# Ten gate and up groups of the first two intermediate tiles evicted by ScalarE and summed by GpSimd

### What is the reference?

```python
# x: 2048 tokens x 1024; I = 3584; scales for each group of 128 inputs
Wg = dequant(gate_q, gate_s)   # W[o, i] = q[o, i] * s[o, i // 128]
Wu = dequant(up_q, up_s)
Wd = dequant(down_q, down_s)
gate_score = jax.nn.silu(jnp.einsum('bsh,ih->bsi', x, Wg))
intermediate = gate_score * jnp.einsum('bsh,ih->bsi', x, Wu)
return jnp.einsum('bsi,hi->bsh', intermediate, Wd)
```

### What was edited?

In tile 0 the units 4, 5, 10, 11, 20, 21, 26 and 27, and in tile 1 the units 8 and 9, are evicted by ScalarE, with their scale, into `down_tmp` or into `spare_b`, a view of the part of `h_parts` that is not in use yet. GpSimd adds the two spare values of a half tile together (tile 0) and then adds them to the gate or up sum when VectorE's last addition to it is made. Silu, the product with up, and the first two uses of `down_tmp` wait for these additions.

```diff
@@ -203,6 +203,9 @@
         gu_done = sem("gu_done")
         gu_first = sem("gu_first")
         gu_added = sem("gu_added")
+        spare_out = sem("spare_out")
+        spare_sum = sem("spare_sum")
+        spare_added = sem("spare_added")
         silu_done = sem("silu_done")
         h_done = sem("h_done")
         h_hi = sem("h_hi")
@@ -405,10 +408,20 @@
             before = (0, 32)[t] if isinstance(t, int) and t < 2 else 36 * t - 6
             return before + sum(in_use(t, n) for n in range(slot + 1))
 
+        SPARE = ((4, 5, 10, 11, 20, 21, 26, 27), (8, 9))
+
+        def by_spare(t, kind, unit):
+
+            return kind == "gu" and isinstance(t, int) and t < 2 and unit in SPARE[t]
+
+        def spares_made(t, unit):
+
+            return t * len(SPARE[0]) + SPARE[t].index(unit) + 1
+
         def adds_made(t, slot):
 
-            before = (0, 28)[t] if isinstance(t, int) and t < 2 else 32 * t - 6
-            return before + sum(in_use(t, n) and not is_first(n) for n in range(slot + 1))
+            before = (0, 20)[t] if isinstance(t, int) and t < 2 else 32 * t - 16
+            return before + sum(in_use(t, n) and not is_first(n) and not by_spare(t, *SLOTS[n]) for n in range(slot + 1))
 
         def has_prev(t):
             return not (isinstance(t, int) and t == 0)
@@ -458,6 +471,8 @@
             return gu_t[:, mat, :, :].rearrange("p k o -> p (k o)")
 
         h_flat = h_parts.rearrange("p a b c d -> p (a b c d)")
+
+        spare_b = h_flat[:, 4 * HALF:8 * HALF].bitcast(F32).rearrange("p (a n) -> p a n", a=2)
 
         def h_part(t, half, part):
             return h_flat[:, bass.ds((t % 2) * (4 * HALF) + (half * 2 + part) * HALF, HALF)]
@@ -640,6 +655,8 @@
                 if is_first(before):
                     unit = SLOTS[before][1]
                     pe.wait_ge(gu_first, tile_of * 4 + (2 * (unit // 16) + unit % 2 + 1))
+                elif by_spare(tile_of, *SLOTS[before]):
+                    pe.wait_ge(spare_out, spares_made(tile_of, SLOTS[before][1]))
                 else:
                     pe.wait_ge(gu_added, adds_made(tile_of, before))
 
@@ -923,7 +940,25 @@
                 run(acc_of[:, half, :], gu_pair(GU_SLOT[16 * mat + half] % 3), ACT.Copy,
                     scale=scale[:, :, :].rearrange("p t k -> p (t k)")[:, bass.ds(t * KT, 1)]).then_inc(gu_first, 1)
 
+            def spare_copy(t, idx):
+
+                mat, g, half = idx // 16, idx // 2 % 8, idx % 2
+                act.wait_ge(gu_done, units_made(t, GU_SLOT[idx]))
+                if g == 5:
+                    dst = spare_b
+                    if mat == UP:
+                        act.wait_ge(spare_sum, half + 1)
+                else:
+                    dst = down_tmp
+                    if mat == UP or t:
+                        act.wait_ge(spare_added, 2 * (mat + 2 * t - 1) + half + 1)
+                scale = gate_scale if mat == GATE else up_scale
+                run(dst[:, half, :], gu_pair(GU_SLOT[idx] % 3), ACT.Copy, scale=scale[:, t, g:g + 1])\
+                    .then_inc(spare_out, 1)
+
             def silu(t, half):
+                if isinstance(t, int) and t < 2:
+                    act.wait_ge(spare_added, 4 * t + half + 1)
                 act.wait_ge(gu_added, adds_made(t, GU_SLOT[14 + half]))
 
                 wait_pos(act, h_lo, t * 2 + (half - 1))
@@ -943,6 +978,8 @@
                     scale = down_scale[:, :, :].rearrange("p h t -> p (h t)")[:, bass.ds(t + (d % 8) * NI, 1)]
 
                 act.wait_ge(down_added, n + 1)
+                if isinstance(n, int) and n < 2:
+                    act.wait_ge(spare_added, 6)
                 buffer = (n if isinstance(n, int) else slow_rank(d)) % 2
                 for c in range(2):
                     act.wait_ge(down_done, 2 * n + (c + 1))
@@ -954,6 +991,8 @@
                 for idx in range(32):
                     if idx in (0, 1, 16, 17):
                         first_group(t, idx // 16, idx % 2)
+                    if by_spare(t, "gu", idx):
+                        spare_copy(t, idx)
                     for back, d in downs(t, idx):
                         if not by_dve(d):
                             down_copy(t - back, d, 12 * (t - back) + slow_rank(d))
@@ -1123,7 +1162,10 @@
                 if g == 1:
                     dve.wait_ge(gu_first, t * 4 + (2 * mat + half + 1))
                 else:
-                    dve.wait_ge(gu_added, adds_made(t, GU_SLOT[idx - 2]))
+                    prev = idx - 2
+                    if by_spare(t, "gu", prev):
+                        prev -= 2
+                    dve.wait_ge(gu_added, adds_made(t, GU_SLOT[prev]))
                 v.scalar_tensor_tensor(
                     out=acc_of[:, half, :], in0=gu_pair(slot % 3),
                     scalar=scale[:, :, :].rearrange("p t k -> p (t k)")[:, bass.ds(t * KT + g, 1)],
@@ -1153,7 +1195,7 @@
 
             def tile(t):
                 for idx in range(32):
-                    if idx // 2 % 8:
+                    if idx // 2 % 8 and not by_spare(t, "gu", idx):
                         add_group(t, idx)
                     for back, d in downs(t, idx):
                         if by_dve(d):
@@ -1240,7 +1282,25 @@
             def hidden(t, half):
                 pool.wait_ge(silu_done, t * 2 + (half + 1))
                 pool.wait_ge(gu_added, adds_made(t, GU_SLOT[30 + half]))
+                if isinstance(t, int) and t == 0:
+                    pool.wait_ge(spare_added, 2 + half + 1)
                 g.tensor_tensor(h_sb[:, half, :], h_sb[:, half, :], u_acc[:, half, :], ALU.mult).then_inc(h_done, 1)
+
+            def spare_total(mat, half):
+
+                pool.wait_ge(spare_out, 4 * mat + 2 + half + 1)
+                g.tensor_tensor(down_tmp[:, half, :], down_tmp[:, half, :], spare_b[:, half, :], ALU.add)\
+                    .then_inc(spare_sum, 1)
+
+            def spare_add(t, mat, half):
+                if t:
+                    pool.wait_ge(spare_out, len(SPARE[0]) + half + 1)
+                else:
+                    pool.wait_ge(spare_sum, 2 * mat + half + 1)
+                pool.wait_ge(gu_added, adds_made(t, GU_SLOT[16 * mat + 14 + half]))
+                acc_of = g_acc if mat == GATE else u_acc
+                g.tensor_tensor(acc_of[:, half, :], acc_of[:, half, :], down_tmp[:, half, :], ALU.add)\
+                    .then_inc(spare_added, 1)
 
             def hidden_lo(t, half):
                 pool.wait_ge(h_hi, t * 2 + (half + 1))
@@ -1252,6 +1312,12 @@
                     for back, d in downs(t, idx):
                         if not by_dve(d):
                             add_down(12 * (t - back) + slow_rank(d), d // 8, d % 8)
+                    if not has_prev(t) and idx in (11, 27):
+                        for half in range(2):
+                            spare_total(idx // 16, half)
+                    if isinstance(t, int) and (t, idx) in ((0, 15), (0, 31), (1, 15)):
+                        for half in range(2):
+                            spare_add(t, idx // 16, half)
                     if idx in POOL_AT and has_prev(t):
                         kind, half = POOL_AT[idx]
                         if kind == "h":
```

### Where does the old version spend its time?

One profiled execution on the slowest core, in us unless ns is written; L12 is line 12 of the kernel. 1 busy time (PEld: TensorE's weight loads), 2 busy tenths in 40 slices (PEclk: granted clock), 3 DMA queues, 4 the chain that ended last, 5 costly groups with the idle time before them and its releaser, 6 DMA issues. The chain is left out here.

```text
span 2072.5 us, 35869 instructions
## 1 busy us (share of the span) xinstructions
PE 1997.5 (96%) x10380; PEld 952.7 (46%) x10380; DVE 1561.4 (75%) x1552; ACT 1232.2 (59%) x1988; POOL 1348.1 (65%) x769
## 2 busy tenths in 40 slices
PE   9999999999998999899999999999999999999986
PEld 5555554554554444334444444444444444444434
DVE  6566667667664300699999999999999999999996
ACT  5577777777774311246666666666665666666652
POOL 1455645545553000069888988888888888898885
PEclk9999999999998999999999999999999999999998
DMA  9576676766767372122122112212221212221226
GB/s 271 133 176 167 157 175 159 164 171 154 173 166 185 92 245 76 32 60 51 46 66 66 46 51 61 71 46 51 53 78 46 51 46 73 58 51 46 63 86 247
DMA packets 397931, 217.95 MB, mean 105 GB/s; under 512 B 335427, under 2 KB 372291, under 8 KB 395846
## 3 DMA queue, kind: packets, MB, share of 16 engines
q1 hardware_dynamic: 397894, 217.46, 39.8%
HBM read 94.73 MB, written 41.94 MB: 66 GB/s over the span
## 5 line engine op out<-in xcount | busy, mean ns | idle before, releaser
L1237 POOL TENSOR_TENSOR acc<-acc,lower 128x1024 f32<-128x1024 f32 x327 | 770.4, 2365 | 162.3 <-ACT lower L950 162.2
L655 PE MATMUL banks<-xt,lower 128*128 128x512 f16 x3584 | 857.1, 379 | 13.5 <-DVE lower L1127 8.7
L950 ACT ACTIVATE lower<-banks,down_scale 128x512 f32<-128x512 f32 x654 | 414.4, 684 | 381.4 <-PE banks L680 295.9
L1127 DVE SCALAR_TENSOR_TENSOR lower<-banks,gate_scale,lower 128x1024 f32<-128x1024 f32 x392 | 479.0, 1278 | 143.4 <-PE banks L655 142.4
L655 PEld LDWEIGHTS banks<-xt,lower 128*128 128x128 f16 x3584 | 343.4, 98 | 458.2 <-DVE lower L1127 74.2
L505 PE MATMUL banks<-wt,xt_tile 128*128 128x512 f16 x2304 | 527.9, 379 | 0.0
L1127 DVE SCALAR_TENSOR_TENSOR lower<-banks,up_scale,lower 128x1024 f32<-128x1024 f32 x392 | 479.2, 1278 | 26.6 <-PE banks L655 23.6
L680 PE MATMUL banks<-lower 128*128 (+1 forms) x1792 | 462.3, 382 | 12.0 <-DVE acc L1180 11.8
L1199 POOL TENSOR_TENSOR stacks<-unit,stacks 128x512 f16<-128x512 f32 x192 | 246.8, 1309 | 295.1 <-ACT stacks L779 295.1
L505 PEld LDWEIGHTS banks<-wt,xt_tile 128*128 (+1 forms) x2304 | 218.4, 98 | 229.9 <-issue 1.1
L680 PEld LDWEIGHTS banks<-lower 128*128 (+1 forms) x1792 | 172.5, 98 | 230.7 <-issue 13.0
(11 more groups left out here) (64 smaller groups left out, 1228.5 us busy)
## 6 DMA issues: line engine op xcount, KB each, us to landing
v_scratch<-stacks SPq DMA_DIRECT2D x16, 1024.0 KB, 3.9
lower<-in_L_ffn_gate_q_dram SPq DMA_DIRECT2D x28, 512.0 KB, 3.6
lower<-in_L_ffn_up_q_dram SPq DMA_DIRECT2D x28, 512.0 KB, 4.4
lower<-in_L_ffn_down_q_dram SPq DMA_DIRECT2D x28, 512.0 KB, 3.9
x_tile<-in_L_attn_x_dram SPq DMA_DIRECT2D x16, 512.0 KB, 3.5
xt_scratch<-xt_tile SPq DMA_DIRECT2D x16, 512.0 KB, 2.9
ctx_scratch<-ctx_parts SPq DMA_DIRECT2D x64, 128.0 KB, 2.1
lower<-ctx_scratch SPq DMA_DIRECT2D x4, 2048.0 KB, 8.8
```

The source lines that it names most:

```text
L655: last = mm(psum[:, 2 * (slot % 3) + c, :], gu_t[:, mat, g, :], xt[:, (2 * half + c) * CT:(2 * half + c + 1) * CT, part, g, :], start=(par ...
L950: run(down_tmp[:, buffer, c * BANK:(c + 1) * BANK], psum[:, 6 + c, :], ACT.Copy, scale=scale)\
L1127: v.scalar_tensor_tensor(out=acc_of[:, half, :], in0=gu_pair(slot % 3), scalar=scale[:, :, :].rearrange("p t k -> p (t k)")[:, bass.ds(t * ...
L1237: g.tensor_tensor(acc[:, half, ho, :], acc[:, half, ho, :], down_tmp[:, buffer, :], ALU.add).then_inc(down_added, 1)
```

### What were the times without the change?

| | |
|---|---|
| median of 3 runs | 2074.03 us |
| profiled execution, its own time | 2074.31 us |
| its span in the trace | 2072.5 us |
| TensorE (PE) matmul busy | 1997.5 us, 96% |
| VectorE (DVE) busy | 1561.4 us, 75% |
| ScalarE (ACT) busy | 1232.2 us, 59% |
| GpSimd (POOL) busy | 1348.1 us, 65% |
| mean granted TensorE clock | 0.991 of full speed (2.4 GHz) |

### Faster or slower?

About level: a run takes 0.21% less time than it did.

The kernel with the change takes 2069.86 us (median of 14 runs, 2067.29 to 2071.57) against 2074.03 us (14 runs, 2072.8 to 2076.79). The ratio is 0.9979 with a 95% interval of 0.997 to 0.9987: 4.2 us or 0.21% faster, with an interval of about 2.7 to 6.2 us. So it is faster, but whether it is by more or less than 0.2% the runs can't say.

A forecast was written before the change was run, and what follows sets the result against it. The prediction took VectorE's additions to set the pace where the change acts, with bank waits cutting the gain. Gains of 1.4 + 0.9 + 1.1 = 3.4 us gave 2070.7 us, range 2068.9 to 2072.5 us.

The forecast's parts named there:

- VectorE bounds the stretch: Where the change acts: VectorE sets the pace, an addition every 1.20 us, 18.81 us per half; TensorE needs only 13.8 us.
- A unit holds its pair until it is evicted, and the unused down slots make some wait for the unit two before: Tile 0's gate half: groups wait for banks, VectorE idles about 3.3 of 4.8 us spared; ends about 1.4 us earlier.
- In the up half silu stands ahead of the spare copies, and waits for GpSimd: Tile 0's up half: silu, its 1.28 us table load and a 2.35 us GpSimd addition limit the gain to 0.9 us.
- Tile 1's gate half gives 1.1 us: Tile 1's gate half, with two additions taken off VectorE: a gain of about 1.1 us.
- GpSimd's additions are off the path, and the first down copy comes 0.8 us late without harm: Down products: GpSimd's additions finish long before; first slow down copy about 0.8 us late, before TensorE needs its banks.
- The sum, 3.4 us, stays to the end: Start of tile 1's up half comes 3.4 us earlier; TensorE has no idle time afterwards, so 2070.7 us in total.
- The way to a slower time, three waits for GpSimd that hold a pair each for 2.35 us: ScalarE, working in order: three waits lose 7.1 us against 3.4 gained, ending near 2077.7 us; chance of slower 0.07.

### Why the time fell by 4 us and not by more

The main cause: before, VectorE's additions set the pace of tile 0 and of tile 1's gate half, one each 1.20 us, while TensorE could have made a group in 0.86 us. The change takes ten of these additions, 12 us, off VectorE, and 3.77 us of them reach the end of the stage: the time from the first gate matmul to the first down matmul fell from 56.84 to 53.07 us. The rest went into new idle time of VectorE: behind each of the five pairs of groups that ScalarE evicts it stands idle for 1.13 to 2.36 us, 7.75 us together. With the pairs of banks handed out strictly in turn (the unused down slots no longer skip one), and the same ScalarE and GpSimd work, the stretch took 48.62 us and the kernel 2065.19 us. Whether ten groups taken off VectorE singly, and not two in a row, would leave less idle time was not tested.

Point by point:

- *VectorE bounds the stretch.* Right. With the pairs handed out strictly in turn and all additions left on VectorE, the rows of 14 additions stayed at 16.8 us and the stretch took 54.42 us; only with ten additions taken away as well did it go to 48.62 us.
- *A unit holds its pair until it is evicted, and the unused down slots make some wait for the unit two before, so that VectorE idles 3.3 of the 4.8 us it is spared in tile 0's gate half; gain 1.4 us.* Right: that half went from 18.81 to 17.32 us, 1.49 us. VectorE's rows of additions got 4.62 us shorter in it, and 2.00 + 1.13 = 3.13 us of new idle time came in. The Trainium skill (Perfetto Trace Analysis, Matmuls) says that matmul groups should rotate through different banks, so that an eviction overlaps the next group's matmuls. The trace agrees: where a unit got the pair of the unit two before, TensorE stood for 1.27 us until that pair was evicted, and with the three pairs taken strictly in turn these waits were gone and the stretch of the changed kernel was 4.45 us shorter.
- *In the up half silu stands ahead of the spare copies, and waits for GpSimd; gain only 0.9 us.* The order was right and the waiting wrong. Measured are 1.13 us. With silu moved behind the copies the half took 17.32 us in place of 17.68 us, so its place costs 0.36 us, where the forecast had 1.4 - 0.9 = 0.5 us for place and wait together. But silu never waited for GpSimd: it started 22.43 us after the first gate matmul with GpSimd's additions and without them, since GpSimd's addition was over near 860.65 and ScalarE's own copy only at 861.7. The step that failed is "silu itself now waits for a GpSimd addition", a wait that is in the code but is met before it is reached.
- *Tile 1's gate half gives 1.1 us.* Right: 16.83 to 15.66 us, 1.17 us.
- *GpSimd's additions are off the path, and the first down copy comes 0.8 us late without harm.* Right in effect: with the additions left out the stretch was 53.07 us, unchanged. There are ten of these additions, four partial and six final. The copy came 898.41 - 893.63 = 4.78 us after the first down matmul, where it came after 3.55 us before, so 1.2 us late and not 0.8 us; ScalarE waited 1.38 us for GpSimd ahead of it, and TensorE went on.
- *The sum, 3.4 us, stays to the end.* The terms measured 1.49, 1.13 and 1.17 us, 3.8 us in all; the forecast was 0.4 us short, about half of it in the up half. (2074.03 - 3.4 is 2070.6 us, 0.1 us below the 2070.7 us forecast.) The prediction gave 0.71 to a change of at most 0.2%; measured is 0.21%, with an interval of 0.13% to 0.30%, so the runs don't settle that choice. The total fell by 4.2 us, within an interval of 2.7 to 6.2 us, which holds 3.8 us. The remaining 0.4 us can't be attributed: the parts of the kernel that no edit touches scatter by more. In the six profiled executions the first gate matmul came at 838.43 to 840.56 us, and from the first down matmul to the last long row of output transposes it took 1154.86 to 1155.88 us.
- *The way to a slower time, three waits for GpSimd that hold a pair each for 2.35 us.* It didn't occur. In the stretch ScalarE's copies of the ten groups waited for TensorE's matmuls alone, never for GpSimd, TensorE waited only 0.2 us for them, and leaving GpSimd's additions out changed the stretch by nothing.

One worry would have been that GpSimd slows VectorE, now that both add at once. The rows show no cost of it: VectorE's four additions from 872.17 to 877.03 took 4.86 us with GpSimd busy over all but 0.3 us of them (870.98 to 875.67, and again from 875.98), and the four from 848.50 took the same 4.86 us with GpSimd idle until 853.30. By the Trainium skill (SBUF — State Buffer, Who interferes with whom) a VectorE instruction with at most one input in SBUF, outside its two-port modes, does not contend with GpSimd, and these have one input in PSUM; the trace agrees.

### What carries over to other kernels?

When the engine that evicts PSUM is the bound, moving an eviction elsewhere can be worth less than its time: count how the units hold the buffers in their fixed order, and step through it with measured durations, from a unit's matmul start to the start of its eviction and on to the next unit's start. Look first at which buffer a unit waits for: here a round in which some slots stay unused cost the changed kernel 4.45 us, more than the 3.77 us that the change won, and mending it together with the change gave 8.22 us, more than the 6.19 us of both alone. A wait that an edit adds is a cost only if its condition is met later than the engine reaches it, so set the two times beside each other before putting a price on it.

### What was not expected of the hardware?

The stretch repeats almost exactly while the kernel doesn't. In two different kernels (with and without GpSimd's additions) it took 53.07 us, while the time at which it began differed by 840.56 - 838.43 = 2.13 us, and single runs of the changed kernel were spread over 4.3 us. Here a difference of 0.1% is better read from the stage's own rows than from the total.
